# Negated score maxima as three extra contraction rows, and second-layer stack loads by 16 heads, in a two-layer decoder

### Which function is being tuned?

```python
# layer 0 (q, k rotated, k and v repeated 4 times over the heads)
scores = jnp.einsum('bhqd,bhkd->bhqk', q, k) * scale
scores = jnp.where(causal, scores, jnp.finfo(scores.dtype).min)
attn = jax.nn.softmax(scores, axis=-1)
out = jnp.einsum('bhqk,bhkd->bhqd', attn, v)
...
# layer 1
scores = jnp.einsum('bhqd,bhkd->bhqk', q, k) / math.sqrt(hd)
scores = jnp.where(causal, scores, -jnp.inf)
att = jax.nn.softmax(scores, axis=-1)
out = jnp.einsum('bhqk,bhkd->bhqd', att, v)
```

### What was edited?

The three bf16 parts of the negated maxima are laid down for 16 heads (48 columns instead of 96) and transposed as before. ScalarE copies them to `npartT`, waits for its own copy, and issues three transfers, which put part q of the 16 heads into contraction row 96 + q of `qstack`. The same three rows of `kstack` hold ones, set once. The score matmul of `probs` contracts over 99 rows, and the matmul with `pick` is gone. The `probs` steps wait for the transfers. In the second layer the loads of the stacks cover 16 heads (two chunks) instead of 8, so there are 48 in place of 96, and the first peak of a half waits for all of the half. The weaving tables are changed too.

```diff
@@ -61,6 +61,9 @@
 MID = 128.0
 Q_START, Q_END = 107, SEQ - 1
 KB = 256
+MP = 3
+AUG = STK + MP
+TWO_ONES = float(np.array([0x3F803F80], np.uint32).view(np.float32)[0])
 
 
 BANK = 512
@@ -72,15 +75,15 @@
 
 
 AFTER = {
-        "start": [8, 9, 9, 9, 9, 10, 13, 14, 15, 15],
-        "ahead0": [0, 1, 3, 5, 5, 6, 6, 6, 7, 9, 11, 12, 14, 15, 15, 16],
-        "ctxq": [0, 0, 0, 0, 7, 7, 7, 31],
-        "ahead": [2, 4, 5, 7, 7, 7, 18, 18, 18, 18, 18, 18, 19, 20, 22, 24, 24, 25, 32, 34, 35, 35, 35, 35, 35,
-        36, 38, 40, 41, 42],
-        "batch": [1, 2, 3, 3, 3, 4, 4, 6, 7, 10, 10, 11, 12, 14, 15, 15, 16, 16, 16, 16, 17, 19, 19, 20, 20, 20,
-        20, 20, 20, 20, 20, 20, 21, 22, 22, 23, 25, 25, 25, 25, 25, 25, 25, 25, 28, 29, 29, 30, 36, 36, 37, 37, 40, 40,
-        41, 43, 44, 46, 46, 46, 46, 46, 48, 48, 48, 48, 48, 48, 53, 54, 55, 56, 57, 58, 64, 65, 78, 80],
-        "batch1x": [3, 5, 5, 6, 7, 7, 14, 17],
+        "start": [8, 9, 9, 10, 10, 11, 14, 14, 14, 14],
+        "ahead0": [0, 1, 3, 5, 5, 7, 7, 7, 7, 9, 10, 12, 14, 14, 14, 16],
+        "ctxq": [0, 5, 5, 5, 10, 15, 22, 22],
+        "ahead": [2, 3, 5, 7, 7, 7, 18, 18, 18, 18, 18, 18, 18, 20, 22, 24, 24, 25, 32, 33, 33, 33, 34, 35, 35,
+        35, 37, 39, 41, 42],
+        "batch": [1, 2, 3, 3, 3, 4, 4, 6, 7, 10, 10, 11, 12, 14, 15, 15, 16, 16, 16, 16, 16, 16, 16, 16, 23, 23,
+        23, 23, 23, 23, 23, 23, 23, 23, 23, 23, 25, 25, 25, 25, 25, 25, 25, 25, 28, 29, 29, 30, 33, 33, 34, 34, 34, 34,
+        34, 34, 42, 42, 42, 42, 43, 43, 43, 44, 44, 48, 48, 50, 56, 57, 58, 59, 60, 60, 60, 61, 73, 76],
+        "batch1x": [2, 3, 5, 5, 6, 10, 15, 17],
         "queries": [2, 4, 4, 4],
         "queries0": [12, 31, 48, 62, 87, 99, 114],
         "queries1": [84, 140, 141, 141, 153, 155, 162, 173, 178, 178, 183, 190, 201, 223, 230],
@@ -399,15 +402,14 @@
         bf1 = bf0
         res = sb("res", [P, 2, D])
         identf = sb("identf", [P, P])
-        tables_f = att[:, 56 * KB:56 * KB + 3 * P + H]
-        tables = sb("tables", [P, 3 * P + H], BF16)
+        tables_f = att[:, 56 * KB:56 * KB + 3 * P]
+        tables = sb("tables", [P, 3 * P], BF16)
         identb, causalQ, causalK = (tables[:, i * P:(i + 1) * P] for i in range(3))
-        pick = tables[0:STK, 3 * P:3 * P + H]
         onesb = sb("onesb", [P, P], BF16)
         rope = sb("rope", [P, TB, 2, HD])
         nmax = sb("nmax", [P, 2, TB, HALF])
-        npart = sb("npart", [P, 2, TB, STK], BF16)
-        npartT = sb("npartT", [STK, 2, SEQ], BF16)
+        npart = sb("npart", [P, 2, TB, MP * HALF], BF16)
+        npartT = sb("npartT", [MP * HALF, 2, SEQ], BF16)
         rden = sb("rden", [P, 2, HALF])
         stats = sb("stats", [P, NT, 10])
         qs = sb("qs", [P, 10])
@@ -448,9 +450,11 @@
         part2_ready = sem("part2_ready")
         tok_ready = sem("tok_ready")
         qk_high, qk_mid, qk_low = sem("qk_high"), sem("qk_mid"), sem("qk_low")
-        feats_stored = [sem(f"feats_stored{s}") for s in range(3)]
-        stacked = [sem(f"stacked{c}") for c in range(DC)]
+        feats_stored = [[sem(f"feats_stored{s}_{i}") for i in range(2)] for s in range(3)]
+        stacked = [sem(f"stacked{i}") for i in range(2)]
         npart_ready = sem("npart_ready")
+        kones_ready = sem("kones_ready")
+        shift_landed = [sem(f"shift_landed{i}") for i in range(2)]
         x_ready = sem("x_ready")
         xres_ready = sem("xres_ready")
         a1_ready = sem("a1_ready")
@@ -512,6 +516,16 @@
 
             eng.wait_ge(free[place[name][0]], place[name][1])
 
+        def shift_in(eng, L, b, half):
+
+            eng.wait_ge(shift_landed[half], 16 * MP * (L * B + b + 1))
+
+        def shift_out(dma, L, b, half):
+
+            for q in range(MP):
+                dma(qstack[STK + q:STK + q + 1, half * HALF:(half + 1) * HALF, :],
+                    npartT[q * HALF:(q + 1) * HALF, half, :]).then_inc(shift_landed[half], 16)
+
         def stack_names(L, b, half):
             return [("stack", L, b, half, tl) + part for tl in range(TB) for part in STACK_PARTS]
 
@@ -549,7 +563,7 @@
             return kT[0:XD, kv, b * KEYS:(b + 1) * KEYS]
         xres_rank = ranks(lambda st: st[:2] in (("ffn", 0), ("xT", 2), ("xT", 4)))
 
-        feats_out = nc.dram_tensor("feats", [B, DC, 3, P, 2, SEQ], BF16).ap()
+        feats_out = nc.dram_tensor("feats", [B, 2, 3, DC, P, SEQ], BF16).ap()
 
         block = ctx.enter_context(nc.Block())
 
@@ -577,34 +591,39 @@
             def store(b, c, part):
 
                 sp.wait_ge((qk_high, qk_mid, qk_low)[part], b * DC + c + 1)
-                sp.dma_start(feats_out[b, c, part], feats[:, b, part, c, :, :]).then_inc(feats_stored[part], 16)
-
-            def load(b, c, part):
-
-                sp.wait_ge(feats_stored[part], 16 * (b * DC + c + 1))
+                sp.dma_start(feats_out[b, :, part, c, :, :].rearrange("w p t -> p w t"),
+                             feats[:, b, part, c, :, :]).then_inc(feats_stored[part][c % 2], 16)
+
+            def load(b, half, part):
+
+                for c in range(2):
+                    sp.wait_ge(feats_stored[part][c], 16 * (b * 2 + half + 1))
                 if part == 0:
-                    filled(sp, ("probs", b, 1 - b, 2 * c + 1))
+                    filled(sp, ("probs", b, 1 - b, half * NGH + NGH - 1))
+                heads = slice(half * HALF, (half + 1) * HALF)
                 for which, stack in enumerate((qstack, kstack)):
-                    src = feats_out[b, c, part, :, which, :].rearrange("(h d) t -> d h t", d=HD)
+                    src = feats_out[b, which, part, 2 * half:2 * half + 2, :, :].rearrange("c (h d) t -> d (c h) t", d=HD)
                     for s in slots[part][which]:
-                        sp.dma_start(stack[s * HD:(s + 1) * HD, c * 8:(c + 1) * 8, :], src).then_inc(stacked[c], 16)
+                        sp.dma_start(stack[s * HD:(s + 1) * HD, heads, :], src).then_inc(stacked[half], 16)
 
             def stacks(b):
 
-                for c in range(DC):
-                    store(b, c, 0)
-                    if c:
-                        load(b, c - 1, 2)
-                    store(b, c, 1)
-                    load(b, c, 0)
-                    store(b, c, 2)
-                    load(b, c, 1)
-                load(b, DC - 1, 2)
+                for half in range(2):
+                    store(b, 2 * half, 0)
+                    if half:
+                        load(b, 0, 2)
+                    store(b, 2 * half, 1)
+                    store(b, 2 * half, 2)
+                    for part in range(3):
+                        store(b, 2 * half + 1, part)
+                        if part:
+                            load(b, half, part - 1)
+                load(b, 1, 2)
 
             for c in range(DC):
                 w(xT[:, c, :], chunks("xT")[:, c, :], f"xT{c}")
                 w(wqkv0[:, c, :], chunks("wqkv0")[:, c, :], f"wqkv0{c}")
-            w(tables_f, io["tables"], "tables")
+            w(tables_f, io["tables"][:, 0:3 * P], "tables")
             for dst, name in ((rope, "rope"), (identf, "identf"), (emask, "emask")):
                 w(dst[:], io[name], "consts")
             for i, name in enumerate(("s1", "z1", "s2", "z2")):
@@ -680,7 +699,6 @@
             arrived(pool, "tables")
             nc.gpsimd.tensor_copy(tables[:, :], tables_f).then_inc(tables_ready, 1)
             nc.gpsimd.memset(onesb[:, :], 1.0).then_inc(cleared, 1)
-            nc.gpsimd.memset(npart[:, :, :, :], 0.0).then_inc(cleared, 1)
             nc.gpsimd.memset(vaug[:, :, :, HD:], 1.0).then_inc(cleared, 1)
             link(nc.gpsimd.memset(powers[:, 0:2], 0.5))
             link(nc.gpsimd.memset(powers[:, 2:3], -0.5))
@@ -771,6 +789,8 @@
                 V.tensor_scalar(qs[:, 6:7], qs[:, 6:7], float(CTX), None, ALU.mult).then_inc(qs_ready, 1)
                 dve.wait_ge(qs_ready, 1)
 
+            V.memset(att[STK:AUG, 16 * KB:32 * KB], TWO_ONES).then_inc(kones_ready, 1)
+
             for st in steps:
                 k = st[0]
                 if k == "rope":
@@ -796,7 +816,7 @@
                     V.tensor_tensor(crs_h[:, :, 0:8], src[:, :, 8:16], over_heads(sin[:, 0:8]), ALU.mult)
                     V.tensor_tensor(crs_h[:, :, 8:16], src[:, :, 0:8], over_heads(sin[:, 8:16]), ALU.mult)
                     if t == 0:
-                        dve.wait_ge(cleared, 3)
+                        dve.wait_ge(cleared, 2)
                     link(V.tensor_copy(vaug[:, t, 0:KV0, 0:HD],
                                        ps[:, nh * HD:(nh + KV0) * HD].rearrange("p (h d) -> p h d", h=KV0)))
                     release(V.tensor_tensor(rot, rot, crs, ALU.add), name)
@@ -865,9 +885,7 @@
                 elif k == "shift":
                     _, L, b, half = st
                     released(dve, ("peak", L, b, half * NGH + NGH - 1))
-                    if L == 0 and b == 0:
-                        dve.wait_ge(cleared, 2)
```

(25 more changed lines are left out.)

### What does the profiler show before the change?

How to read it: one execution, slowest core, us unless ns; L and a number is a source line. 1 busy time by engine, 2 the same in 40 slices (tenths; PEclk the granted TensorE clock), 3 DMA queues, 4 the chain that set the end, 5 groups by cost and what they waited for, 6 DMA issues and landing times.

```text
span 682.2 us, 11468 instructions
## 1 busy us (share of the span) xinstructions
PE 620.6 (91%) x4452; PEld 478.6 (70%) x4452; DVE 394.6 (58%) x764; ACT 311.8 (46%) x613; POOL 162.3 (24%) x130
## 2 busy tenths in 40 slices
PE   7669889799969889997999998999999999999995
PEld 3548666558547577675698986888788777879862
DVE  1685446742577435653601288656867878778624
ACT  1646442443213333035433376656666655657620
POOL 1008620031000220000100002444444433445411
PEclk9988899899989999999999999899999999999999
DMA  7810012002540404582004301000000000000000
GB/s 271 287 62 2 2 36 89 1 1 62 152 128 19 108 25 133 161 236 52 0 1 112 74 1 61 2 0 1 1 1 1 2 1 31 1 2 1 1 1 31
DMA packets 48084, 36.73 MB, mean 54 GB/s; under 512 B 21408, under 2 KB 38560, under 8 KB 48032
## 3 DMA queue, kind: packets, MB, share of 16 engines
q1 hardware_dynamic: 48032, 36.01, 17.9%
HBM read 31.80 MB, written 4.19 MB: 53 GB/s over the span
## 4 chain that ended last, share of the span: by engine, by line
PE 74%; DVE 12%; ACT 8%; issue 4%; POOL 1%; DMA 0%; POOLq 0%; ACTq 0%; SPq 0%; DVEq 0%
PE psum L1319 15%; PE psum L1602 5%; PE psum L1569 4%; PE psum L1325 4%; PE psum L1327 4%; PE psum L1326 4%; PE psum L1339 3%; PE psum L1397 3%; PE psum L1404 3%; PE psum L1587 3%; PE psum L1428 3%; PE psum L1588 2%; PE psum L1558 2%; PE psum L1589 2%; PE psum L1559 2%
## 5 line engine op out<-in xcount | busy, mean ns | idle before, releaser
L713 POOL TENSOR_TENSOR att<-att,xrden 128x768 f32<-128x768 f32 x64 | 94.0, 1468 | 190.9 <-DVE xrden L1022 190.9
L1139 ACT ACTIVATE att<-psum 128x1536 f32<-128x1536 f32 x32 | 46.4, 1451 | 81.0 <-PE psum L1408 81.0
L1014 DVE TENSOR_REDUCE xnb<-psum 128x1 f32<-128x768 f32 x64 | 61.1, 954 | 24.8 <-PE psum L1560 24.7
L726 POOL TENSOR_TENSOR stats<-stats,powers 128x1 f32<-128x1 f32 x24 | 16.3, 679 | 224.7 <-DVE stats L745 224.7
L1404 PE MATMUL psum<-att 96*128 96x256 bf16 (+1 forms) x256 | 59.3, 249 | 4.6 <-ACT att L1139 3.6
L1280 ACT ACTIVATE att<-psum,xnb 128x768 f32<-128x768 f32 x64 | 57.9, 904 | 11.7 <-DVE xnb L1014 11.6
L1406 PE MATMUL psum<-npartT,tables 96*128 96x256 bf16 (+1 forms) x256 | 57.3, 246 | 0.0
L1569 PE MATMUL psum<-identf,att 128*128 128x128 f32 x384 | 53.3, 275 | 3.7 <-DVE wxqlow_b L1031 3.6
L1397 PE MATMUL psum<-att 96*128 96x128 bf16 (+1 forms) x256 | 43.4, 259 | 8.3 <-DVE nmax L863 8.1
L1408 PE MATMUL psum<-tables 128*128 128x128 bf16 x256 | 50.7, 221 | 0.0
L1290 ACT ACTIVATE end<-psum 128x512 fp32r<-128x512 f32 x64 | 27.9, 488 | 45.3 <-PE psum L1569 45.0
(11 more groups left out here) (216 smaller groups left out, 1516.7 us busy)
## 6 DMA issues: line engine op xcount, KB each, us to landing
att<-feats SPq DMA_DIRECT2D x96, 64.0 KB, 2.4
feats<-att SPq DMA_DIRECT2D x24, 128.0 KB, 2.1
wts<-in_wxq SPq DMA_DIRECT2D x16, 144.0 KB, 2.6
wts<-in_wxo SPq DMA_DIRECT2D x4, 576.0 KB, 8.0
wts<-in_ctx SPq DMA_DIRECT2D x1, 2048.0 KB, 10.0
wts<-in_wo SPq DMA_DIRECT2D x2, 1024.0 KB, 9.8
wts<-in_wf SPq DMA_DIRECT2D x2, 1024.0 KB, 9.9
wts<-in_ctxT SPq DMA_DIRECT2D x1, 2048.0 KB, 9.1
```

What stands on the lines that cost most here:

```text
L713: nc.gpsimd.tensor_tensor(v, v, xrden[:, u % 4:u % 4 + 1].to_broadcast([P, KEYS]), ALU.mult).then_inc(xnorm_ready, 1)
L1014: V.tensor_reduce(xnb[:, u % 4:u % 4 + 1], ps[:, 0:KEYS], AX.X, ALU.max, negate=True).then_inc(xnb_ready, 1)
```

### What were the times without the change?

| | before |
|---|---|
| time, median of 3 runs | 688.23 us (682.06 to 688.36) |
| profiled execution | 684.1 us, span 682.2 us |
| mean granted TensorE clock | 0.976 |
| PE busy | 620.6 us (91%) |
| DVE busy | 394.6 us (58%) |
| ACT busy | 311.8 us (46%) |
| POOL busy | 162.3 us (24%) |
| share of the chain that ended last | PE 74%, DVE 12%, ACT 8%, issue 4% |

### What was expected?

TensorE was taken to set the pace in the two attention layers, with a serial tail of scores and exponentials. 688.2 - 23 + 3 + 3 + 3 = 674 us, then 673 for the new order; range 661 to 684.

### Faster or slower?

The edit cost 3.6% of the run time.

The changed kernel takes 712.0 us (median, 707.6 to 713.3) beside 687.7 us before: the ratio is 1.036, 95% interval 1.029 to 1.043. It is slower by about 24 us. In the profiled executions, whose spans are 711.3 and 682.2 us, all of it lies in the attention part: the last exponential of the second layer starts at 348.1 us instead of 317.1, and what follows lasts about as long as before (363 us beside 365).

The account below looks back on a forecast made before the run.

Parts of the forecast that it names:

- the loads by 16 heads: Second layer's stack loads: half the issues; first peaks wait for two chunks but other work is woven before them; counted zero.
- the new order of steps: Changed weaving of steps in the attention layers: should recover some time, taking the sum from 674 to 673 us.
- the landing of the small transfers: Before the scores: about 2.1 us each; only the first half has little work ahead, about 3 us with the issue.
- ScalarE's issues: ScalarE's queue: about 10 us over eight halves plus a short wait for its copy; 3 us delays exponentials on the path.
- The matmuls were to give back 23 us: Attention layers: removing 256 matmuls that add negated maxima saves 23 us, both where TensorE is never idle and in the tail.
- the three more contraction rows: Score matmuls: three more contraction rows should cost nothing, as the count of columns stays the same.
- strongest way to a slower kernel: Second layer's first peaks stall on both chunks' loads, 8 us per batch; ScalarE delays exponentials by 16; 697 us in all.
- 3 us for the reductions: Attention layers: 3 us of the matmul saving is lost where VectorE's reductions, not TensorE, end the wait.

### Why was the prediction wrong?

The forecast was 673 us and faster; the kernel took 712. The main cause of the loss is the loading of the second layer's stacks by 16 heads: with these loads alone put back to 8 heads, the changed kernel took 689.5 us instead of 712.0, and TensorE's 12.8 us of waits on them were gone. By single steps, each a kernel timed on the chip: leaving out the 256 matmuls gives 687.6 to 674.6 (-13.0); bringing the maxima by small transfers instead, 696.5 (+21.9); the new order, 689.5 (-7.0); the loads by 16 heads, 712.0 (+22.5). These times come from three series of runs, in which the kernel before took 686.8 to 687.7 us, so a step from one series to another can be off by a microsecond or more. The small transfers cost nearly as much as the loads; what they cost within the new order was not timed by itself.

1. The prediction counted the loads by 16 heads as zero: half the issues, and other work before the first peaks. This step failed, and it is the 22.5 us. What sets the end is when the last load lands. With the loads put back to 8 heads, the first chunk's are issued from 166.6 to 173.2 us, under the projections of the second, and the first peak, which needs only them, starts at 181.2 us. With 16, the loads are issued from 173.7 us on and the first peak needs both chunks; 1.5 MB and the remaining stores stand in one queue, a store takes 7.36 us to land and the last load 6.09, and the first peak starts at 190.5 us after TensorE has idled for 5.5 us. (The changed kernel was 3.7 us behind by then, before any of these loads; the rest of the 9.3 us is the grouping.) Neither the DRAM layout (710.3 us with the old one) nor the size of a transfer (710.7 us with each load issued as two of 64 KB) changes that.

   The waits are only half of it. Between the profiled executions with 16 and with 8 heads (spans of 711.3 and 686.4 us) TensorE has 13.7 us more idle time and 11.2 us more busy time, for the same matmuls at a lower granted clock (0.946 beside 0.964). By place, 7.5 us of the difference lie between the first stores of the two batches and 13.5 us between there and the last exponential, where TensorE waits 7.3 us for loads and the clock is 0.88 instead of 0.98. The remaining 3.7 us lie ahead of the first store, are not from the loads, and stay unexplained; the two executions also lie 2.4 us further apart than the medians do (24.9 beside 22.5).

   The other work woven before the first peaks was not enough; in the order of before the same grouping costs 9 us (695.9 beside 686.8) or, with the small transfers in place, 6.5 us (703.0 beside 696.5). So the 22.5 us belong to the grouping together with the new order of steps, in which TensorE waits three times for the loads, 12.8 us in all, and not twice, 8.3 us. In the old order the other work did cover the first batch, as the prediction said (0.8 us of waits, or 0.6 with the small transfers in place), and not the second (7.5 and 7.7).

2. The prediction held that only the first half has little work ahead of its scores, so that the landing of the small transfers costs 3 us and ScalarE's issues 3 more. This step failed: 21.9 us. An issue takes ScalarE 0.51 to 0.74 us, not the 0.43 that it takes SyncE, and it is the landing that TensorE waits for. In the order of before, the scores of the last half start 0.04 us after the copy of the maxima, so every microsecond of the new route stands on the path: two issues of 0.51 and 0.61 us, then 1.86 us to the landing, 3.1 us in all. Where a load of 2 MB had just been issued, with loads of 144 KB behind it, the last transfer, of 8 KB, took 6.19 us. The waits for these transfers are 16.0 us in that kernel, in four places. Against the kernel that only leaves out the matmuls, TensorE is idle for 13.2 us more (82.6 beside 69.4) and busy for 9.1 us more (612.5 beside 603.4), although it runs nearly the same matmuls; that second part goes with the clock, 0.952 beside 0.970. The Trainium skill, "DMA: Bandwidth & Descriptors", section "Queues, rings and completion order", says that the rings of SyncE and ScalarE lie on the same 16 engines, and that an engine takes turns between them packet by packet. By that, a small transfer on another queue still shares the engines with the large one; the trace agrees, with 1.86 us alone and 6.19 us beside the load, though the turns themselves are not seen in it.

3. The matmuls were to give back 23 us. Right in kind, mis-sized: 13 us. In the serial tail the saving is whole, 0.66 us in a group of four heads. Over the kernel, TensorE's busy time fell by 17.2 us (620.6 to 603.4) and its idle time rose by 7.8 (61.6 to 69.4), with 11.1 us of waits for VectorE's reductions instead of 8.1. Half of the dropped matmuls belong to the first layer, 10.9 us by their steps of 0.11 and 0.06 us. But up to the second layer's first store the execution without them is only 2.2 us shorter (158.0 beside 160.1): TensorE was busy for 5.2 us less and idle for 3.0 us more, at a clock of 0.91 instead of 0.95. What set that clock was not tested, so how the missing 10 us divide between waits and clock stays open. That the three more contraction rows cost nothing held: a score matmul of 256 columns steps by 0.11 us with 96 rows and with 99.

4. The granted clock was not in the sum at all. Kernel by kernel, TensorE's matmuls are nearly the same ones in the change and in the kernel that only leaves out the selection matmuls, but they took 619.1 us busy beside 603.4. Those 15.7 us go with the lower mean clock, 0.946 beside 0.970: in the changed kernel the clock is 0.50 from 188 to 194 us, after TensorE had been idle since 185.0. The Trainium skill, "TensorE: Matmul & The Clock Gate", section "What's actually happening", names two levels, 1.2 GHz after idling and 2.4 GHz when busy; the trace agrees, with 0.11 us for 128 columns at the low level and 0.06 at the full one. Together with 22.8 us more idle time (92.2 beside 69.4) these are the 38.5 us between the two spans, 711.3 and 672.8.

5. The new order of steps was to recover 1 us. With loads by 8 heads it recovers 7 (696.5 to 689.5), since the small transfers are waited for less, 6.9 us instead of 16.0. With loads by 16 it costs 9 (703.0 to 712.0). Which of the six changed tables does it was not tried.

The prediction's own strongest way to a slower kernel had the first peaks stall on the loads of two chunks, 16 us in all, and ScalarE's issues delay the exponentials by another 16. That gave 697 us, without the 3 us for landing and 3 us for the reductions that its own sum holds, and slower got 6 in 100. The stall on the loads was real: 12.8 us of waits, and 22.5 us in time with the slower matmuls. The other 16 were near in size (21.9 us) for another reason, the wait of TensorE for the landing and not the delay of the exponentials.

### What carries over to other kernels?

Grouping transfers to halve their issues moves the first of them behind the last of their producers: ask when the last one lands and who is waiting, not how many issues there are. A value that goes from one engine to the next in 0.04 us cost 3.1 us by a transfer here, and 7.6 when a bulk load was in flight; take such a route only where the order of steps shows that long a stretch of other work. And add to a new long wait of TensorE the matmuls behind it: after 5.5 us idle they ran at half the clock here, 0.11 us for 128 columns instead of 0.06.

### What was not expected of the hardware?

The DMA engines can be fuller and move less. In stages of 2 us (PE, PEld, DVE, ACT, POOL busy, PEclk, DMA share, GB/s), first the changed kernel while the loads queue up, then the kernel before:

```profile
178.00:180.00 2.00, 2.00 (x6) 0.95 (x5) 1.22 (x2) 0.00 (x0) 0.00 (x0) 1.00 1.26 84
```

```profile
172.00:174.00 2.00, 2.00 (x9) 1.01 (x6) 0.65 (x2) 1.83 (x3) 0.00 (x0) 1.00 0.56 169
```

A share of 1.26 moves 84 GB/s, a share of 0.56 moves 169, and the rows that the loads read are 512 bytes long in both. Loads of 64 KB in the same place show it too (1.25 at 116 GB/s), and so does the other DRAM layout, by its landing times (5.6 us for a load, 4.6 for a store). In these kernels it appears where many loads are outstanding at once; why the packets then take so long stays open.
